# Sums of squares of the attention output from three bfloat16 parts instead of one float32 product, and placed behind the first output tile

## The chip, the cores and the metric

One Trainium2 chip, one core of it. The metric is the device time of one execution in microseconds (us), the median of the runs of a kernel. The kernel is written engine by engine, with a program of its own for each: TensorE (PE in the profile, with PEld for its weight loads), VectorE (DVE), ScalarE (ACT), GpSimd (POOL) and SyncE (SP). Each program runs in its written order and waits on semaphores.

## The reference, cut to what matters

A vision tower of one layer on 16 images of 36 tokens, 576 tokens in all, 256 channels, float32: patches are normalised and projected to tokens; then differential attention with 8 heads, then a mixture of 8 experts with a shared network. What the change touches is the normalisation of each head's output and its projection:

```python
attn = softmax(A1) - lam * softmax(A2)
O = jnp.einsum('bhqk,bhkd->bhqd', attn, V)
rms = jnp.sqrt(jnp.mean(O * O, axis=-1, keepdims=True) + EPS)
O = O / rms * rms_scale
O = O * (1.0 - LAMBDA_INIT)
O = O.transpose(0, 2, 1, 3).reshape(B, N, H * 2 * dh)
return jnp.einsum('bne,de->bnd', O, Wo)
```

For each head and token a mean of 256 squares is needed. Its inverse root scales the head's part of the output row.

## The kernel before, in words

**Units and steps.** The attention is cut in 16 units: a unit is one head and one half of the tokens (288), two units to a head. The programs of all engines go through steps s, written by hand: steps 0 to 3, a hardware loop of two rounds over steps 4 to 11, steps 12 to 14, and then an end written out singly. In step s TensorE projects queries and keys of unit s+1 (four products, `project` 0 to 3), transposes the attention matrix of unit s-1 (`attn_transpose`), applies it to the tokens (`attend`), multiplies part of the output weights, makes the scores of unit s+1 and the values of unit s-1. Each float32 product of this stage is three products of rounded parts (`mm3`, lines 404 to 407), so lines 405, 406 and 407 stand for most of TensorE's work.

**The sums of squares.** When the values of a unit are in PSUM, ScalarE copies them (`o_hi`, line 980) and squares them into `sq`, two channels to a pair. POOL adds the two squares of a pair into `sqs` (`add_squares`, line 1718; float32, 128 channels by 288 tokens). When both units of a head are there, TensorE sums `sqs` over its 128 partitions: `square_sums` (line 562) has one float32 product for each of the five token tiles (128, 128, 128, 128 and 64 tokens), with `sqs` as the weights and a column of ones as the moving operand, into columns 0 to 4 of PSUM bank 7 (line 559). The profile counts each such float32 product as two.

**Who uses the sums.** VectorE makes mean squares of them (`mean_squares`, line 1287, two instructions), POOL raises them to the power -1/2 (line 1739), and VectorE adds each output tile, scaled by that, to the rows `h` (`add_tile`, line 1272). The output tiles of a head (`output_tile`, line 570, six products each) lie in PSUM banks 6, 7, 6, 7, 6, by `F_BANK`. So the product of tile 1 (bank 7) waits until the mean squares have been read out of that bank (`dve_stat`), and that of tile 2 (bank 6) waits until tile 0 has been added (`dve_f`):

```python
elif t == 1:
    pe.wait_ge(dve_stat, hd + 1 + 2 * it)
else:
    pe.wait_ge(dve_f, 5 * hd + t - 1 + 10 * it)
```

**The order in an odd step** s from 3 to 13, for head (s-3)/2. TensorE: projections 0 and 1, the transposes, projection 2, the sums of squares, projection 3, attend, output tiles 0, 1 and 2, scores, values. VectorE (`step`, line 1306): subtract the row maxima of the scores (line 1247), mean squares, row sums of the exponentials (line 1252), add tile 0, reciprocals, add tile 1, scale by lambda, the lower parts of the attended tokens (`ax_lo`, line 1295), add tile 2, masks and maxima of the next scores, the lower parts of the values (`o_lo`, line 1302). POOL (`step`, line 1723): lower parts of the V weights and of the output weights (line 1670, 128x512 each), the power, the weighting of the exponentials (lines 1712 and 1716, which wait for VectorE's scaling by lambda), and the pair sums of the last unit (line 1720).

**In an even step** there are no sums. TensorE has output tiles 3 and 4, VectorE adds them ahead of reciprocals and scaling, and POOL first makes the lower parts of the query and key weights (line 1670, 128x1024).

**The end.** Heads 0 to 5 get their sums in steps 3 to 13. Head 6 gets them singly, ahead of `attend` of unit 14 (line 636). Head 7's come in two groups: tiles 0 and 1 (line 644) when unit 14 is there, and tiles 2 to 4 (line 667) when unit 15 is there; the norms of the next layer hang on these. `keep_busy` are products of ones that keep TensorE at work meanwhile.

Of the kernel before, what the change touches and what calls it, by code (L numbers as in the profile page):

```python
# [18 lines left out]
BF16 = mybir.dt.bfloat16  # L19
# [42 lines left out]
def build(nc, x, tokw, consts, pe_tab, g2, wqk, wv, wo, ident_d, masks, wg, tri_d, route_d, s12, s3, w12, w3, wexp, out):  # L62
    ctx = ExitStack()
    with ctx:
# [71 lines left out]
        with ExitStack() as second:  # L136
            hT = [sb(f"hT{i}", [P, DC, TOK], F32R, home=second) for i in range(2)]
            qkT = sb("qkT", [P, 4, HALF], home=second)
            qk_raw = sb("qk_raw", [P, 2, 4 * D], home=second)
            v_raw = sb("v_raw", [P, 2 * D], home=second)  # L140
            o_raw = sb("o_raw", [P, 2 * D], home=second)
            qks = [sb(f"qks{i}", [P, 2, 4 * D], F32R, home=second) for i in range(2)]
            vs = [sb(f"vs{i}", [P, 2, 2 * D], F32R, home=second) for i in range(2)]
            os_ = [sb(f"os{i}", [P, 2, 2 * D], F32R, home=second) for i in range(2)]
            xg = sb("xg", [GRP, 2 * GRPS, D], home=second)
            prob = sb("prob", [GRP, 2 * GRPS, GRP], home=second)
            masked = sb("masked", [GRP, 2 * GRPS, GRP], home=second)
            smax = sb("smax", [GRP, 2 * GRPS], home=second)
            ssum = sb("ssum", [GRP, 2 * GRPS], home=second)
            rsum = sb("rsum", [GRP, 2 * GRPS], home=second)  # L150
            attn = sb("attn", [GRP, GRPS, GRP], home=second)
            aT = sb("aT", [GRP, HALF], home=second)
            axT = [sb(f"axT{i}", [P, DC, HALF], F32R, home=second) for i in range(2)]
            oT = [sb(f"oT{i}", [P, 2, DC, TOK], F32R, home=second) for i in range(2)]
            sq = sb("sq", [P, DC, HALF], home=second)
            sqs = sb("sqs", [P, 2, TOK], home=second)


        h2T = [sb(f"h2T{i}", [P, DC, TOK], F32R) for i in range(2)]
# [79 lines left out]
        act_hi = sem("act_hi")  # L239
        act_o = sem("act_o")  # L240
        dve_o = sem("dve_o")
        pool_sq = sem("pool_sq")
        pe_stat = sem("pe_stat")
        dve_stat = sem("dve_stat")
# [67 lines left out]
        ld_12 = [sem(f"ld_12_{i}") for i in range(2)]  # L312
        ld_3 = [sem(f"ld_3_{i}") for i in range(2)]
        block = ctx.enter_context(nc.Block())

        def tcols(t):
            return slice(P * t, P * t + TROWS[t])
# [93 lines left out]
        def _(pe):  # L411
# [144 lines left out]

            def sum_squares(hd, t, bank):

                return nc.tensor.matmul(ps[0:TROWS[t], bank, t:t + 1], sqs[:, hd % 2, tcols(t)], ones[:, 0:1],  # L559
                                        start=True, stop=True)  # L560

            def square_sums(hd, it):
                pe.wait_ge(pool_sq, 2 * hd + 2 + 4 * it)
# [33 lines left out]
            def step(s, it=0):  # L597
# [4 lines left out]
                    attn_transpose(s, it)  # L602
                if s + 1 < UNITS:
                    project(s + 1, it, 2)
                if s % 2 == 1 and s >= 3:
                    square_sums((s - 3) // 2, it)
                if s + 1 < UNITS:
                    project(s + 1, it, 3)
                if 1 <= s <= UNITS:
                    attend(s - 1, it)  # L610
                if s >= 3:
                    if s % 2 == 1:
                        output_tiles((s - 3) // 2, it, (0, 1))
                    else:
                        output_tiles((s - 4) // 2, it, (3, 4))
                if s <= 2:
# [300 lines left out]
        def _(act):  # L917
# [62 lines left out]
            def o_hi(u, it, e):  # L980
# [2 lines left out]
                copy(oT[0][:, (u // 2) % 2, e, HALF * (u % 2):HALF * (u % 2) + HALF], ps[:, 2 + e, 0:HALF],  # L983
                     rms[:, e:e + 1]).then_inc(act_hi, 1)
                if u >= 1 and e == 0:
                    act.wait_ge(pool_sq, u + 4 * it)
                nc.scalar.activation(sq[:, e, :], ps[:, 2 + e, 0:HALF], ACT.Square).then_inc(act_o, 1)

            def step(s, it=0):
# [134 lines left out]
        def _(dve):  # L1124
# [152 lines left out]
            def add_tiles(hd, it, tiles):  # L1277

                for t in tiles:
# [4 lines left out]
                    dve.wait_ge(pe_f, 5 * hd + t + 1 + 10 * it)  # L1284
                    add_tile(t, F_BANK[t])

            def mean_squares(rows, cols, bank):

                c = 1.0 / (OUT_C * OUT_C)
# [16 lines left out]
            def step(s, it=0):  # L1306
                if 0 <= s < UNITS:
                    subtract_max(s, it)
                if s % 2 == 1 and s >= 3:
                    hd = (s - 3) // 2  # L1310
                    dve.wait_ge(pe_stat, hd + 1 + 2 * it)
                    if hd >= 1:
                        dve.wait_ge(pool_rinv, hd + 2 * it)
                    mean_squares(P, slice(0, 4), 7)
                    mean_squares(64, slice(4, 5), 7).then_inc(dve_stat, 1)
                hd, tiles = ((s - 3) // 2, [0, 1]) if s % 2 == 1 else ((s - 4) // 2, [3, 4])
                adding = s >= 3
                if 0 <= s < UNITS:
                    row_sum(s, it)
                if adding:  # L1320
                    add_tiles(hd, it, tiles[0:1])
                if 0 <= s < UNITS:
                    row_reciprocal(s, it)
                if adding:
                    add_tiles(hd, it, tiles[1:2])
                if 0 <= s < UNITS:
                    lambda_scale(s, it)
                if 1 <= s <= UNITS:
                    ax_lo(s - 1, it)
                if adding and s % 2 == 1:  # L1330
                    add_tiles(hd, it, [2])
                if s == 0:
# [77 lines left out]
            step(14)  # L1410

            subtract_max(15, 0)
            dve.wait_ge(pe_stat, 7)
            dve.wait_ge(pool_rinv, 6)
            mean_squares(P, slice(0, 4), 7)
# [6 lines left out]
            add_tiles(6, 0, (2, 3))  # L1422
            o_lo(14, 0, (0,))
            o_lo(14, 0, (1,))
            dve.wait_ge(pe_f, 35)
            add_tile(4, 4)

# [9 lines left out]
            for t in range(2):  # L1437
                dve.wait_ge(dve_f, 36 + t)
                row_stats(t)
                row_mean(t)  # L1440
            o_lo(15, 0)
            for t in range(2):
                normalise(t)
            dve.wait_ge(pe_stat, 9)
# [220 lines left out]
        def _(pool):  # L1665
# [51 lines left out]

            def add_squares(u, it):
                pool.wait_ge(act_o, 2 * u + 2 + 8 * it)
                G.tensor_tensor(sqs[:, (u // 2) % 2, HALF * (u % 2):HALF * (u % 2) + HALF], sq[:, 0, :], sq[:, 1, :],  # L1720
                                ALU.add).then_inc(pool_sq, 1)

            def step(s, it=0):
                if s % 2 == 0 and (s + 2) // 2 < HEADS:
# [143 lines left out]
```

## Time and profile before

| | us |
|---|---|
| median of 3 runs (lowest and highest) | 332.51 (330.89 to 332.9) |
| the profiled execution, its own time | 331.26 |
| its span, first to last instruction | 329.4 |
| TensorE busy in the span | 311.2 (94%) |
| VectorE busy | 197.0 (60%) |
| ScalarE busy | 137.1 (42%) |
| POOL busy | 148.4 (45%) |
| mean granted TensorE clock | 0.985 of full |

The span is one execution. The attention takes its first 60% or so, the experts the rest. Times below are from the span's start. A product's busy time is its stay in the pipeline, longer than the distance to the next one, so work on TensorE is read from start to start.

### The profile page before, as it was taken

The numbers are of one execution on the slowest core, as the hardware profiler recorded it, in microseconds if no ns is written. First come the engines' busy times: TensorE is split into PE (matmuls) and PEld (weight loads), VectorE is DVE, ScalarE is ACT, GpSimd is POOL, SyncE is SP. The second block draws the span as 40 slices with busy tenths as digits, with TensorE's granted clock in tenths as the row PEclk, the third lists the DMA queues.
The fourth block names the chain that finished last, engine by engine and source line by source line (L and its number), as shares of the span: only waits on it lengthen the run. The fifth ranks groups of instructions, "written<-read, shape, count | busy, mean of one in ns | idle before, by whom it ended". The sixth has DMA issues, their size and how long they took to land.

```text
span 329.4 us, 6413 instructions
## 1 busy us (share of the span) xinstructions
PE 311.2 (94%) x2232; PEld 283.7 (86%) x2232; DVE 197.0 (60%) x499; ACT 137.1 (42%) x333; POOL 148.4 (45%) x167
## 2 busy tenths in 40 slices
PE   7898989999999999999999999999589999999993
PEld 6888979999999999999999998989467777777982
DVE  2987686577665676656987658586234443332325
ACT  3752537656457555566455341323112332222210
POOL 2372427766666765666653835257001222222204
PEclk9999999999999999999999999799799999999998
DMA  7921795250703407041171000024212122210042
GB/s 250 306 90 56 224 290 217 51 215 2 263 2 99 166 0 263 0 152 48 28 308 50 0 3 0 34 96 154 72 34 66 49 64 66 65 50 32 32 146 72
DMA packets 17815, 33.88 MB, mean 103 GB/s; under 512 B 2780, under 2 KB 11548, under 8 KB 16764
## 3 DMA queue, kind: packets, MB, share of 16 engines
q1 hardware_dynamic: 16572, 30.24, 28.2%
q0 software_dynamic: 1216, 3.28, 2.9%
q8 instruction: 16, 0.26, 0.3%
q14 instruction: 11, 0.09, 0.1%
HBM read 26.94 MB, written 6.57 MB: 102 GB/s over the span
## 4 chain that ended last, share of the span: by engine, by line
PE 75%; DVE 9%; POOL 6%; issue 5%; DMA 3%; ACT 1%; SPq 1%; POOLq 0%; DVEq 0%
PE ps L405 13%; PE ps L788 12%; PE ps L407 11%; PE ps L406 11%; PE ps L811 6%; PE ps L536 6%; PE ps L507 4%; POOL slot_scratch L1791 3%; PE ps L559 3%; PE ps L415 2%; DMA region<-in_x 2%; PE ps L800 2%; PE ps L521 1%; PE ps L768 1%; DVE bns L1155 1%
## 5 line engine op out<-in xcount | busy, mean ns | idle before, releaser
L1796 POOL DMA_INDIRECT result_scratch<-yrow,slot x16 | 15.7, 984 | 64.8 <-DVE yrow L1614 64.8
L788 PE MATMUL ps<-we,xcol 128*128 x128 | 43.5, 464 | 0.9 <-DVE xcol L1591 0.9
L405 PE MATMUL ps<-hT,qks 128*128 128x288 f32 x128 | 39.8, 311 | 0.0
L406 PE MATMUL ps<-hT,qks 128*128 128x288 f32 x128 | 37.7, 294 | 0.0
L407 PE MATMUL ps<-hT,qks 128*128 128x288 f32 x128 | 37.7, 294 | 0.0
L1712 POOL TENSOR_TENSOR prob<-prob,rsum 108x648 f32<-108x648 f32 x15 | 19.1, 1271 | 35.5 <-DVE rsum L1262 35.4
L919 ACT ACTIVATE qkT<-ps 128x288 f32<-128x288 f32 x64 | 26.0, 410 | 21.0 <-PE ps L407 21.0
L919 ACT ACTIVATE oT<-ps,cst 128x288 fp32r<-128x288 f32 x32 | 16.0, 500 | 43.2 <-PE ps L407 43.2
L788 PEld LDWEIGHTS ps<-we,xcol 128*128 128x128 f32 x128 | 23.0, 193 | 8.8 <-issue 1.4
L1608 DVE TENSOR_TENSOR ehid<-ps,esil 128x352 f32<-128x352 f32 x16 | 8.4, 525 | 35.3 <-PE ps L788 25.1
L1274 DVE SCALAR_TENSOR_TENSOR hx<-ps,rinv,hx 128x256 f32<-128x256 f32 (+1 forms) x40 | 19.2, 480 | 15.3 <-PE ps L407 11.2
L1090 ACT ACTIVATE esil<-ps 128x352 f32<-128x352 f32 x16 | 7.4, 463 | 49.2 <-PE ps L788 49.2
L405 PE MATMUL ps<-os,oT 128*128 128x256 f32 (+1 forms) x80 | 24.4, 305 | 0.0
L405 PEld LDWEIGHTS ps<-hT,qks 128*128 128x128 f32 x128 | 24.1, 188 | 0.1
L406 PEld LDWEIGHTS ps<-hT,qks 128*128 128x128 f32 x128 | 24.1, 188 | 0.0
L407 PEld LDWEIGHTS ps<-hT,qks 128*128 128x128 f32 x128 | 24.0, 188 | 0.0
L811 PE MATMUL ps<-we,ehT 128*128 (+1 forms) x96 | 23.5, 381 | 0.0
L536 PE MATMUL ps<-aT,xg 108*128 108x108 f32 (+1 forms) x192 | 23.4, 272 | 0.0
L1670 POOL TENSOR_TENSOR qks<-qk_raw,qks 128x1024 fp32r<-128x1024 f32 (+1 forms) x8 | 21.5, 2684 | 3.9 <-ACT qks L919 3.9
L536 PEld LDWEIGHTS ps<-aT,xg 108*128 108x128 f32 (+1 forms) x192 | 23.0, 191 | 0.1
L1252 DVE TENSOR_REDUCE ssum<-prob 108x6 f32<-108x648 f32 x16 | 13.1, 821 | 16.4 <-ACT prob L973 16.4
L407 PE MATMUL ps<-os,oT 128*128 128x256 f32 (+1 forms) x80 | 22.4, 280 | 0.0
(191 smaller groups left out, 875.5 us busy)
## 6 DMA issues: line engine op xcount, KB each, us to landing
we<-in_wexp SPq DMA_DIRECT2D x8, 1088.0 KB, 5.8
qk_raw<-in_wqk SPq DMA_DIRECT2D x8, 512.0 KB, 7.0
slot_scratch<-zero SPq DMA_DIRECT2D x1, 2064.0 KB, 10.9
xrow<-slot_scratch SPq DMA_DIRECT2D x16, 129.0 KB, 2.1
v_raw<-in_wv SPq DMA_DIRECT2D x8, 256.0 KB, 2.7
o_raw<-in_wo SPq DMA_DIRECT2D x8, 256.0 KB, 3.5
region<-in_x SPq DMA_DIRECT2D x4, 384.0 KB, 6.4
r<-in_w SPq DMA_DIRECT2D x5, 256.0 KB, 2.9
```

Of the source, the lines that this page charges most:

```text
L405: nc.tensor.matmul(o, lhs[0], rhs[0], start=first, stop=False)
L406: nc.tensor.matmul(o, lhs[0], rhs[1], start=False, stop=False)
L407: return nc.tensor.matmul(o, lhs[1], rhs[0], start=False, stop=last)
L507: l = nc.tensor.matmul(ps[0:n, 4 + j, c], qkT[:, 2 * j, c], qkT[:, 2 * j + 1, c], start=True, stop=True)
L536: l = nc.tensor.matmul(ps[:, k, GRP * g:GRP * g + n], xg[0:n, GRPS * (u % 2) + g, P * k:P * k + P], aT[0:n, GRP * g:GRP * g + n], start=Tr ...
L788: l = nc.tensor.matmul(ps[:, 2 * i + j % 2, 0:HID], xcol[:, j % 2, k, :], we[:, bass.ds(e * EW + (2 * i + k) * HID, HID)], start=k == 0, s ...
L811: l = nc.tensor.matmul(ps[:, 6, 0:D], ehT[0:m, j % 2, c, :], we[0:m, bass.ds(e * EW + UPW + c * D, D)], start=c == 0, stop=c == HCH - 1)
L919: return nc.scalar.activation(o, i, ACT.Copy, scale=scale)
L1274: V.scalar_tensor_tensor(h[0:n, t, :], ps[0:n, bank, 0:D], rinv[0:n, t:t + 1], h[0:n, t, :], ALU.mult, ALU.add).then_inc(dve_f, 1)
L1670: return G.tensor_tensor(o, i, hi.bitcast(F32), ALU.subtract).then_inc(done, 1)
L1712: G.tensor_tensor(prob[:], prob[:], rsum[:, :].unsqueeze(2).broadcast_to([GRP, 2 * GRPS, GRP]), ALU.mult).then_inc(weighed, 1)
L1796: G.indirect_dma_start(ys_dram, bass.IndirectOffsetOnAxis(slot[:, j:j + 1], 0), yrow[:, j % 3, :], None, bounds_check=2 * TOK + SLOTS - 1) ...
```

## The change

Three things are changed together, and no DMA.

- TensorE sums bfloat16 numbers. `sqs` becomes three buffers. POOL writes the float32 sum of a pair into the first. A view of the upper 16 bits of each word, `sq_top`, is a bfloat16 number, read with a step of two elements. VectorE takes it away from the word and writes the rest to the second buffer, and once more for the third (`square_rest`); the three upper halves add up to the word. `sum_squares` then has three bfloat16 products to a tile, fifteen to a head, in place of five float32 ones.
- POOL's sum now reports to `pool_sum`, which ScalarE and VectorE wait for; the second rest reports to `pool_sq`, for which TensorE waits as before. From unit 4 on POOL also waits for the sums of two heads earlier (`pe_stat`) before it writes its buffer.
- Places in steps 3 to 13: on TensorE the sums move from ahead of projection 3 to between output tiles 0 and 1. On VectorE the rests of unit s-2 stand ahead of and behind the row sums of every step from 2 on; reciprocals and scaling then follow at once; mean squares stand behind them in odd steps; the adding of tiles stands behind the lower parts of the attended tokens. At the end the rests of units 13, 14 and 15 stand singly, and TensorE's order is as it was.

```diff
-            sqs = sb("sqs", [P, 2, TOK], home=second)
+            sqs = [sb(f"sqs{i}", [P, 2, TOK], home=second) for i in range(3)]
...
+        sq_top = [a[:, :, :].bitcast(BF16).rearrange("p a (n w) -> p a n w", w=2)[:, :, :, 1] for a in sqs]
...
-                return nc.tensor.matmul(ps[0:TROWS[t], bank, t:t + 1], sqs[:, hd % 2, tcols(t)], ones[:, 0:1],
-                                        start=True, stop=True)
+                for i in range(3):
+                    l = nc.tensor.matmul(ps[0:TROWS[t], bank, t:t + 1], sq_top[i][:, hd % 2, tcols(t)], onesb[:, 0:1],
+                                         start=i == 0, stop=i == 2)
+                return l
...
-                if s % 2 == 1 and s >= 3:
-                    square_sums((s - 3) // 2, it)
                 if s + 1 < UNITS:
                     project(s + 1, it, 3)
                 if 1 <= s <= UNITS:
                     attend(s - 1, it)
                 if s >= 3:
                     if s % 2 == 1:
-                        output_tiles((s - 3) // 2, it, (0, 1))
+                        output_tiles((s - 3) // 2, it, (0,))
+                        square_sums((s - 3) // 2, it)
+                        output_tiles((s - 3) // 2, it, (1,))
...
                 if u >= 1 and e == 0:
-                    act.wait_ge(pool_sq, u + 4 * it)
+                    act.wait_ge(pool_sum, u + 4 * it)
...
+            def square_rest(u, i, it):
+
+                p, c = (u // 2) % 2, slice(HALF * (u % 2), HALF * (u % 2) + HALF)
+                if i == 0:
+                    dve.wait_ge(pool_sum, u + 1 + 4 * it)
+                else:
+                    dve.wait_ge(sq_rest, u + 1 + 4 * it)
+                V.tensor_tensor(sqs[i + 1][:, p, c], sqs[i][:, p, c], sq_top[i][:, p, c],
+                                ALU.subtract).then_inc((sq_rest, pool_sq)[i], 1)
...
+                hd, tiles = ((s - 3) // 2, [0, 1]) if s % 2 == 1 else ((s - 4) // 2, [3, 4])
+                adding = s >= 3
+                if 0 <= s < UNITS:
+                    if s >= 2:
+                        square_rest(s - 2, 0, it)
+                    row_sum(s, it)
+                    if s >= 2:
+                        square_rest(s - 2, 1, it)
+                    row_reciprocal(s, it)
+                    lambda_scale(s, it)
                 if s % 2 == 1 and s >= 3:
-                    hd = (s - 3) // 2
                     dve.wait_ge(pe_stat, hd + 1 + 2 * it)
                     if hd >= 1:
                         dve.wait_ge(pool_rinv, hd + 2 * it)
                     mean_squares(P, slice(0, 4), 7)
                     mean_squares(64, slice(4, 5), 7).then_inc(dve_stat, 1)
-                hd, tiles = ((s - 3) // 2, [0, 1]) if s % 2 == 1 else ((s - 4) // 2, [3, 4])
-                adding = s >= 3
-                if 0 <= s < UNITS:
-                    row_sum(s, it)
-                if adding:
-                    add_tiles(hd, it, tiles[0:1])
-                if 0 <= s < UNITS:
-                    row_reciprocal(s, it)
-                if adding:
-                    add_tiles(hd, it, tiles[1:2])
-                if 0 <= s < UNITS:
-                    lambda_scale(s, it)
                 if 1 <= s <= UNITS:
                     ax_lo(s - 1, it)
+                if adding:
+                    add_tiles(hd, it, tiles)
...
             subtract_max(15, 0)
+            square_rest(13, 0, 0)
+            square_rest(13, 1, 0)
             dve.wait_ge(pe_stat, 7)
...
             o_lo(14, 0, (1,))
+            square_rest(14, 0, 0)
+            square_rest(14, 1, 0)
             dve.wait_ge(pe_f, 35)
             add_tile(4, 4)
...
             o_lo(15, 0)
+            square_rest(15, 0, 0)
+            square_rest(15, 1, 0)
             for t in range(2):
                 normalise(t)
             dve.wait_ge(pe_stat, 9)
...
                 pool.wait_ge(act_o, 2 * u + 2 + 8 * it)
-                G.tensor_tensor(sqs[:, (u // 2) % 2, HALF * (u % 2):HALF * (u % 2) + HALF], sq[:, 0, :], sq[:, 1, :],
-                                ALU.add).then_inc(pool_sq, 1)
+                if u >= 4:
+                    pool.wait_ge(pe_stat, u // 2 - 1 + 2 * it)
+                G.tensor_tensor(sqs[0][:, (u // 2) % 2, HALF * (u % 2):HALF * (u % 2) + HALF], sq[:, 0, :], sq[:, 1, :],
+                                ALU.add).then_inc(pool_sum, 1)
```

## Rows read from the trace of the kernel before

**Rows 1.** Busy time by stretch: length, busy of each engine, granted clock, DMA share, GB/s
```profile
60.00:173.00 113.00, 112.79 (x934) 111.20 (x933) 77.80 (x167) 63.99 (x151) 73.29 (x58) 1.00 0.33 116
```

**Rows 2.** Timeline of TensorE in step 7: start, us, engine, line, out<-in
```profile
101.94 1.15 PE L559 MATMUL ps<-ones,sqs 128*128 128x1 f32 x10
...
103.03 0.40 PE L405 MATMUL ps<-hT,qks 128*128 128x288 f32 x1
...
105.96 0.28 PE L405 MATMUL ps<-os,oT 128*128 128x256 f32 x1
...
106.70 0.39 PE L405 MATMUL ps<-os,oT 128*128 128x256 f32 x1
```

**Rows 3.** Timeline of VectorE and POOL in step 7, idle time before in brackets
```profile
100.73 1.11 DVE L1247 TENSOR_TENSOR prob<-masked,smax 108x648 f32<-108x648 f32 x1
...
101.11 1.86 POOL L1670 TENSOR_TENSOR vs<-v_raw,vs 128x512 fp32r<-128x512 f32 x1
...
102.93 1.28 POOL L1670 TENSOR_TENSOR os<-o_raw,os 128x512 fp32r<-128x512 f32 x1
...
103.13 0.22 DVE L1290 TENSOR_SCALAR ms<-ps 128x4 f32<-128x4 f32 x2 [1.29 <-PE ps L559]
...
103.28 0.81 DVE L1252 TENSOR_REDUCE ssum<-prob 108x6 f32<-108x648 f32 x1
...
104.17 1.17 POOL L1739 TENSOR_TENSOR rinv<-ms,mhalf 128x5 f32<-128x5 f32 x1
...
106.16 0.49 DVE L1274 SCALAR_TENSOR_TENSOR hx<-ps,rinv,hx 128x256 f32<-128x256 f32 x1 [2.08 <-PE ps L407]
```

**Rows 4.** Timeline of the only bfloat16 products, those of the routing
```profile
213.37 0.22 PE L735 MATMUL ps<-both,onesb 128*128 128x8 bf16 x3
...
213.45 0.17 PE L735 MATMUL ps<-both,trib 128*128 128x8 bf16 x1
```

**Rows 5.** Timeline of VectorE, POOL and TensorE's loads in step 13
```profile
162.76 1.32 POOL L1670 TENSOR_TENSOR os<-o_raw,os 128x512 fp32r<-128x512 f32 x1
...
162.99 1.37 DVE L1377 TENSOR_TENSOR w3s<-r,w3s 64x256 fp32r<-64x256 f32 x1
...
165.03 0.21 DVE L1290 TENSOR_SCALAR ms<-ps 128x4 f32<-128x4 f32 x2
...
165.91 0.83 DVE L1252 TENSOR_REDUCE ssum<-prob 108x6 f32<-108x648 f32 x1 [0.67 <-ACT prob L973]
...
167.19 0.19 PEld L405 LDWEIGHTS ps<-os,oT 128*128 128x128 f32 x1 [0.21 <-DVE hx L1274]
```

**Rows 6.** A group of VectorE by line and shape: busy us, mean ns
```profile
L1557 DVE TENSOR_TENSOR hh<-hraw,hh 128x288 fp32r<-128x288 f32 x10 | 4.6, 456 | 7.0 <-ACT hh L919 7.0
```

**Rows 7.** Timeline of the end of the attention, heads 6 and 7
```profile
181.74 1.86 POOL L1670 TENSOR_TENSOR vs<-v_raw,vs 128x512 fp32r<-128x512 f32 x1
...
182.24 1.16 PE L559 MATMUL ps<-ones,sqs 128*128 128x1 f32 x10
...
191.03 0.80 POOL L1720 TENSOR_TENSOR sqs<-sq 128x288 f32<-128x288 f32 x1 [2.58 <-ACT sq L987]
...
191.88 0.60 PE L559 MATMUL ps<-ones,sqs 128*128 128x1 f32 x4
...
198.17 0.88 DVE L1394 TENSOR_SCALAR hx<-hx,mv,rstd 128x256 f32<-128x256 f32 x2
...
198.63 0.81 PE L559 MATMUL ps<-ones,sqs 128*128 128x1 f32 x6
...
199.48 0.22 DVE L1290 TENSOR_SCALAR ms<-ps 128x2 f32<-128x2 f32 x2 [0.43 <-PE ps L559]
```

**Rows 8.** Waits of TensorE's weight loads: us in total, times, longest
```profile
PEld ps L405 <- DVE axT L1295: 0.7, 4, 0.2
```

**Rows 9.** Busy time by stretch, as rows 1, around a wait of TensorE
```profile
232.00:234.00 2.00, 0.00 (x0) 0.01 (x1) 0.00 (x0) 0.00 (x0) 0.00 (x0) 1.00 0.60 161
234.00:236.00 2.00, 1.69 (x6) 1.32 (x7) 1.28 (x4) 0.00 (x0) 0.00 (x0) 0.50 0.12 38
```

More of the change, by code:

```diff
@@ L241, in build @@
         dve_o = sem("dve_o")
+        pool_sum = sem("pool_sum")
+        sq_rest = sem("sq_rest")
         pool_sq = sem("pool_sq")
```

## Prediction

> **What bounds the kernel now.** I read first the busy time by stretch: from 60 to 173 us, the steps in which the sums lie, TensorE is at work for 112.79 of 113 us, at the full clock [rows 1]. A step there lasts as long as TensorE's own work, VectorE and POOL are busy two thirds of it, and whatever makes TensorE wait is added in full. Second, the timeline of one odd step, on TensorE and then on VectorE and POOL, to see how far from late each of them is [rows 2, 3]. Step 7 stands for steps 3 to 11. Third, step 13 and the end of the attention, where the order differs [rows 5, 7].
>
> **What the products save.** Ten passes of the five float32 products run from 101.94 to 103.03, 1.09 us, or 0.109 a pass; the product behind them lasts 0.40 where one behind its like lasts 0.28, so the sums cost 1.2 us a head [rows 2]. For bfloat16 the trace has only the routing products, with packed weights: three follow in 0.08, 0.027 each [rows 4]. Fifteen at that pace take 0.40; at the pace of a float32 pass they take 1.64. I take 0.5, near the rows of the same type, with something for the three loads of 64 columns. On TensorE alone 0.7 us a head is saved.
>
> The Trainium skill (TensorE: Matmul & The Clock Gate, section Weight-path perf modes) says that weights other than float32 are loaded several at a time when there are 128 of them, and that the columns may lie packed or with a step. By it the step of two costs nothing and the sum below stands; no row here has such a step, and if it costs what float32 does, the third rival holds.
>
> **What the rests cost.** A rest is a VectorE subtraction with both inputs in SBUF, 288 elements. The nearest row is one of the same size, 0.456 [rows 6]. But such an instruction and POOL's take turns. A subtraction on VectorE that should be short starts at 162.99 under a POOL subtraction that ends at 164.08, lasts 1.37, and ends 0.28 behind it; and POOL's 512 elements take 1.86 when they start under VectorE's subtraction of 100.73 to 101.84, against 1.28 alone [rows 3, 5]. So a rest that meets POOL at work waits for the end of that instruction and then runs some 0.3. Bounds: 0.3 to 0.456, plus at most the POOL instruction ahead.
>
> Step 7, worked through: the first rest is issued at 101.84 and waits for POOL's V weights, until 102.97; it ends at 103.27. POOL's output weights follow until 104.4. The row sum runs beside, 103.28 to 104.09. The second rest waits until 104.4 and ends at 104.7; TensorE knows it at 104.76. TensorE, with the sums gone from their place, ends output tile 0 at 105.96 - 1.2 = 104.76. Nothing is waited for, but with no margin.
>
> **What the new place costs.** This is the main term. The sums start at 104.76 and take 0.5. The mean squares start 0.1 behind the sums (103.03 to 103.13) and take 0.22; then the power, 1.17; then the adding of tile 0, 0.49 [rows 2, 3]. These are 1.88, and with three hand-overs I take 2.05. Step 13 shows this very chain: mean squares start at 165.03, and TensorE, idle for the last 0.21, starts tile 2 at 167.19, 2.16 later, with the adding held for a moment by the row sum of 165.91 [rows 5]. Both ends are thus 1.88 and 2.16. Tile 1 waits for the mean squares and tile 2 for the whole chain, because each needs the bank. Before, projection 3, attend, tile 0 and tile 1 lay between sums and tile 2, 4.76 us from 101.94 to 106.70; now only tile 1 does, some 0.75. So tile 2 starts at 104.76 + 0.5 + 0.1 + 2.05 = 107.41 instead of 106.70: each odd step is 0.7 longer, with the saving taken in. Five of them (steps 3 to 11): +3.6. POOL's weighting, queued behind the power, starts no later than before, since the scaling by lambda no longer stands behind tile 1; VectorE's `ax_lo` stands behind the mean squares, but values come only after tile 2 and the scores.
>
> **Step 13.** VectorE is late here, as it first splits weights of the next stage: its row sum starts only at 165.91 and lasts 0.83 [rows 5]. The second rest comes behind it and ends at about 167.1, TensorE can start at 167.15. It would arrive at 166.98 (167.19 less its wait) - 0.7 for tile 1 - 1.2 = 165.1 and idles for 2 us. Tile 2: 167.15 + 2.65 = 169.8 instead of 167.19, +2.6.
>
> **Even steps.** In four places TensorE waits for `ax_lo`, 0.7 us in all [rows 8]. The adding of two tiles leaves the place ahead of it, two times 0.49; the second rest and a later row sum come in, together about 0.8. I take the waits as gone, -0.7; bounds 0 and -0.7, as nothing else is waited for there.
>
> **The end.** Head 6: POOL's V weights, 181.74 to 183.60, hold the first rest; it ends at 183.9, the second at 184.4; the sums end at 184.95 instead of 183.33 (182.24 plus 1.09): +1.6 [rows 7]. Head 7, first group: the sums started when POOL's sum ended, 191.83; two rests of 0.456 and hand-overs now lie between, +1.0, less 0.25 for six products instead of four passes: +0.75. Second group: likewise +1.0 at 198.63, and the two normalisations of 198.17, 0.88 long, which lay under the sums, now follow the rests and stand ahead of the mean squares, so these start at about 200.4 instead of 199.48: +0.9. Bounds for the end: 2.2, if the first rest slips in ahead of POOL, to 4.3, if every rest meets a POOL instruction.
>
> **Sum.** 3.6 + 2.6 - 0.7 + 1.6 + 0.75 + 0.9 = 8.8 us (2.6%). The span goes from 329.4 to 338.2, the profiled execution's own time from 331.26 to 340.1. It lies 1.25 below the median of the runs, 332.51, so the median goes to 341.3. What follows the attention only shifts.
>
> **Rivals.** All times as medians.
>
> *The covers hold.* The rests do not wait for POOL and VectorE is in time in step 13. Then step 13 costs 0.7 like the others and head 6 only 0.6: 8.8 - 1.9 - 1.0 = +5.9, 338.4. For it: rows 5 show the turns for float32 inputs alone, and here one input has 16 bits. Against it: in step 13 it is the row sum, not a lock, that is late. The Trainium skill (SBUF — State Buffer, section Who interferes with whom) names two SBUF inputs against a GpSimd instruction that reads SBUF as the case that blocks, without regard to type. That speaks for the forecast, and rows 3 and 5 agree for float32. 18%.
>
> *The clock falls too.* TensorE would idle for 2 us in step 13 and 2.3 us at head 6, and a sum has one column. After a wait that held it idle from 232 to 234 us the granted clock was 0.50 in the next 2 us, 1.2 GHz instead of 2.4 [rows 9]. At half clock 2 to 3 us of work take about 1.5 longer; two or three such places give +3 to +4.5, 345. Against it: nothing in the attention lies at half clock now. 15%.
>
> *The loads are slow.* If a load with a step goes at float32 pace, fifteen take 1.64 instead of 0.5: 1.14 for each of seven heads and some 0.8 for head 7, +8.8, 350.1. For it: no row has a step. 12%.
>
> *Faster.* Only TensorE's own work counts and the chain of sums, mean squares, power and adding hides: 0.7 for each of seven heads, 0.6 for head 7 and the 0.7 of the even steps, -6.2, 326.3. Its place is the wait of tile 2, and it decides if the chain behind the sums is shorter than tile 1, 0.75. Against it: the power alone is 1.17 [rows 3]. 5%.
>
> **How the numbers follow.** The forecast has 50%: its own range is 338.5 to 344.5. The range 336 to 349 takes in the first two rivals and leaves the slow loads and the faster case out, 17%. A measurement here tells about 1%, 3.3 us, from no change. Slower by over 1% are the forecast and three rivals, less a little for covers that hold better than I think: 0.90; 0.05 within 1%, 0.05 faster.
>
> **What would show it.** Right: in odd steps TensorE idle about 0.4 ahead of tile 1 behind mean squares and about 1 us ahead of tile 2 behind the adding of tile 0; the fifteen bfloat16 products in about 0.5; an idle stretch of 2 us in step 13 and at head 6, ended by a rest on VectorE; rests of over 0.8 us where POOL works. Wrong: no wait ahead of tile 2, loads of 0.1 us each, a clock below 1.00 before 200 us, or a span under 335.

## The result, and the profile after

The changed kernel takes 347.02 us (median of 4 runs, 345.9 to 348.07) beside 332.58 for the kernel before: the ratio is 1.0444, 95% interval 1.0389 to 1.05. It is slower, as forecast, by 14.4 us instead of 8.8: beyond the forecast's own range, 338.5 to 344.5, and inside the wider one, 336 to 349. The profiled execution took 347.95 us with a span of 346.1; its mean granted clock is 0.951 instead of 0.985.

Busy time by stretch of the changed kernel, with the columns of [rows 1]: first the stretch that TensorE filled to 112.79 us before, then stretches behind step 13 and in head 6.

```profile
60.00:173.00 113.00, 104.54 (x899) 102.61 (x897) 83.93 (x174) 61.42 (x146) 77.19 (x53) 0.98 0.26 98
...
176.00:178.00 2.00, 1.78 (x8) 1.78 (x9) 0.65 (x3) 0.00 (x0) 1.76 (x2) 0.50 0.92 387
...
180.00:182.00 2.00, 2.00 (x10) 2.00 (x10) 1.69 (x3) 0.58 (x2) 0.00 (x0) 0.50 0.00 0
182.00:184.00 2.00, 2.00 (x16) 2.00 (x15) 0.96 (x3) 1.42 (x4) 0.39 (x1) 0.90 0.00 0
196.00:198.00 2.00, 2.00 (x22) 1.97 (x21) 1.30 (x5) 0.00 (x0) 1.07 (x1) 0.51 0.00 0
...
202.00:204.00 2.00, 2.00 (x16) 2.00 (x15) 1.75 (x5) 0.00 (x0) 0.00 (x0) 0.78 0.00 0
```

TensorE now idles 8.5 us in the same 113. The column ahead of the DMA share is the granted clock, which stood at 1.00 up to 200 us in the kernel before; now it shows 0.50, half clock, behind step 13 and again in head 6. Step 7 has it too, from 110.6 to 114.1.

TensorE's waits, in us, times and longest:

```profile
PE ps L409 <- DVE hx L1280: 6.0, 6, 1.4
PE ps L564 <- DVE sqs L1300: 6.0, 4, 2.2
...
PE ps L409 <- DVE ms L1306: 2.2, 6, 0.4
```

The first is tile 2 behind the adding of tile 0, the second the sums behind the second rest, the third tile 1 behind the mean squares. In the kernel before, TensorE's loads waited for the adding of a tile three times, 0.2 us at most; [rows 5] show one of them.

Step 7, timeline of TensorE, then VectorE, then POOL, as [rows 2, 3]:

```profile
107.11 0.64 PE L564 MATMUL ps<-onesb,sqs 128*128 128x1 bf16 x15
108.11 0.38 PE L409 MATMUL ps<-os,oT 128*128 128x256 f32 x1 [0.36 <-DVE ms L1306]
...
110.05 0.39 PE L409 MATMUL ps<-os,oT 128*128 128x256 f32 x1 [0.97 <-DVE hx L1280]
...
103.07 1.11 DVE L1253 TENSOR_TENSOR prob<-masked,smax 108x648 f32<-108x648 f32 x1
104.10 0.45 DVE L1300 TENSOR_TENSOR sqs<-sqs 128x288 f32<-128x288 f32 x1
...
106.30 0.45 DVE L1300 TENSOR_TENSOR sqs<-sqs 128x288 f32<-128x288 f32 x1
...
106.88 1.04 DVE L1268 TENSOR_SCALAR rsum<-rsum,nlam 108x3 f32<-108x3 f32 x1
107.84 0.21 DVE L1306 TENSOR_SCALAR ms<-ps 128x4 f32<-128x4 f32 x2
...
109.51 0.88 DVE L1280 SCALAR_TENSOR_TENSOR hx<-ps,rinv,hx 128x256 f32<-128x256 f32 x2 [0.73 <-POOL rinv L1762]
...
103.44 2.25 POOL L1691 TENSOR_TENSOR vs<-v_raw,vs 128x512 fp32r<-128x512 f32 x1
105.64 2.26 POOL L1691 TENSOR_TENSOR os<-o_raw,os 128x512 fp32r<-128x512 f32 x1
108.21 1.18 POOL L1762 TENSOR_TENSOR rinv<-ms,mhalf 128x5 f32<-128x5 f32 x1 [0.31 <-DVE ms L1306]
```

The chain can be read down the rows: sums 107.11, mean squares 107.84, power 108.21, adding 109.51, tile 2 110.05. It is 2.94 long; the forecast had 2.65. The rests last 0.45 and wait for nobody: it is POOL whose two subtractions grow, from 1.86 and 1.28 [rows 3] to 2.25 and 2.26, and VectorE's own scaling by lambda, 1.04, which ends when POOL's second subtraction does.

Step 13 (the first four rows) and head 6 (the last three), as [rows 5, 7]:

```profile
172.24 0.83 DVE L1258 TENSOR_REDUCE ssum<-prob 108x6 f32<-108x648 f32 x1 [0.44 <-ACT prob L979]
172.99 0.45 DVE L1300 TENSOR_TENSOR sqs<-sqs 128x288 f32<-128x288 f32 x1
...
173.50 0.64 PE L564 MATMUL ps<-onesb,sqs 128*128 128x1 bf16 x15 [1.87 <-DVE sqs L1300]
...
176.22 0.58 PE L409 MATMUL ps<-os,oT 128*128 128x256 f32 x1 [0.81 <-DVE hx L1280]
...
193.28 2.22 POOL L1691 TENSOR_TENSOR vs<-v_raw,vs 128x512 fp32r<-128x512 f32 x1
...
193.93 1.89 DVE L1300 TENSOR_TENSOR sqs<-sqs 128x288 f32<-128x288 f32 x2
...
195.88 0.71 PE L564 MATMUL ps<-onesb,sqs 128*128 128x1 bf16 x15 [2.19 <-DVE sqs L1300]
```

TensorE idles where it was to idle, some 2 us each time. In step 13 the rest comes behind a late row sum; at head 6 the pair of rests takes 1.89 beside POOL's subtraction. The product of tile 2 at 176.22 lasts 0.58 instead of 0.39: half clock has begun.

**One measure for all runs.** POOL makes one pair sum a step, so the distance from one to the next is the length of a step. Up to the pair sum of unit 1 the executions shown below differ by as much as 3.4 us, in steps that the edits hardly touch, so I count from there to the first transposes of the next layer: 141.50 us in the kernel before. Worked out from the starts of these rows in each trace, less the same of the kernel before (us; even: six steps together; head 7 in two groups; an asterisk marks half clock in the step):

```
kernel            s3     s5     s7     s9     s11   even   s13    head6  head7       sum
changed          +0.75  +1.52  +2.58* +1.28  +0.99 -1.74  +5.53* +4.34* +0.69 +0.68 +16.62
changed again    +0.76  +1.51  +0.98  +2.87* +0.97 -1.77  +4.30* +2.87* +0.70 +0.73 +13.92
filled, 2 places +0.76  +3.09* +0.98  +1.26  +1.00 -1.74  +2.71  +1.60  +0.69 +0.66 +11.01
filled, all      +0.76  +1.51  +0.97  +1.28  +0.99 -1.72  +2.70  +1.57  +0.70 +0.66  +9.42
place alone      +1.23  +2.40* +3.05* +1.65  +3.06* -1.69 +3.58* -0.30  -0.04 +0.00 +12.94
parts alone      +1.23  +4.34* +4.22* +4.34* +1.24 +0.81  +5.97* +1.58  +0.69 +0.68 +25.10
parts, overfull  +2.37  +2.45  +2.36  +2.45  +2.37 +0.76  +5.68  +1.67  +0.69 +0.74 +21.54
parts, filled    +1.27  +1.35  +1.27  +1.33  +1.27 +0.79  +3.19  +1.71  +0.69 +0.67 +13.54
scores moved     -0.32  +0.42  -0.10  +0.18  -0.08 -1.87  +2.83* +3.08* +0.70 +0.67  +5.51
turn, head 6     +0.76  +3.07* +0.96  +1.28  +0.97 -1.73  +5.44* +3.53* +0.69 +0.68 +15.65
even order only  -0.01  +0.00  +0.00  +0.01  +0.00 -1.56  +0.00  -0.23  +0.00 +0.00  -1.79
hybrid           -0.34  +0.42  -0.13  +0.19  -0.13 -1.74  +0.01  -0.24  +0.00 +0.00  -1.96
hybrid, values   -1.47  -1.31  -1.38  -1.31  -1.37 +1.64  +0.03  -0.28  +0.01 +0.01  -5.43
```

### The profile page after: what moved, and what is told of

Its sections match the earlier page's. It is cut to its first block, busy times and chain, and to the rows that moved or that the text cites. A ratio compares the mean times of both kernels' runs of the same rounds, so it can differ in the third digit from the quotient of the medians.

```text
span 346.1 us, 6538 instructions
## 1 busy us (share of the span) xinstructions
PE 316.6 (91%) x2272; PEld 288.9 (83%) x2272; DVE 214.4 (62%) x531; ACT 136.5 (39%) x333; POOL 157.7 (46%) x167
## 4 chain that ended last, share of the span: by engine, by line
PE 67%; DVE 13%; POOL 8%; issue 6%; ACT 3%; DMA 2%; SPq 0%; POOLq 0%; DVEq 0%; ACTq 0%
PE ps L409 13%; PE ps L794 11%; PE ps L411 11%; PE ps L410 11%; PE ps L817 6%; PE ps L511 5%; PE ps L540 3%; POOL rinv L1762 2%; DMA region<-in_x 2%; PE ps L806 2%; DVE sqs L1300 1%; DVE hx L1280 1%; POOL os L1691 1%; DVE ssum L1258 1%; POOL rstd L1700 1%
## 5 line engine op out<-in xcount | busy, mean ns | idle before, releaser
L409 PE MATMUL ps<-os,oT 128*128 128x256 f32 (+1 forms) x80 | 26.2, 327 | 8.2 <-DVE hx L1280 6.0
L1743 POOL TENSOR_TENSOR sqs<-sq 128x288 f32<-128x288 f32 x16 | 12.9, 807 | 38.0 <-ACT sq L993 37.9
L1280 DVE SCALAR_TENSOR_TENSOR hx<-ps,rinv,hx 128x256 f32<-128x256 f32 (+1 forms) x40 | 18.1, 478 | 14.9 <-PE ps L411 8.6
L1691 POOL TENSOR_TENSOR qks<-qk_raw,qks 128x1024 fp32r<-128x1024 f32 (+1 forms) x8 | 23.7, 2958 | 3.9 <-ACT qks L925 3.9
L540 PE MATMUL ps<-aT,xg 108*128 108x108 f32 (+1 forms) x192 | 24.7, 281 | 0.0
L540 PEld LDWEIGHTS ps<-aT,xg 108*128 108x128 f32 (+1 forms) x192 | 24.2, 200 | 0.1
L409 PEld LDWEIGHTS ps<-os,oT 128*128 128x128 f32 (+1 forms) x80 | 15.4, 192 | 9.9 <-DVE hx L1280 7.2
```

Of the source, the lines that this page charges most:

```text
L409: nc.tensor.matmul(o, lhs[0], rhs[0], start=first, stop=False)
L540: l = nc.tensor.matmul(ps[:, k, GRP * g:GRP * g + n], xg[0:n, GRPS * (u % 2) + g, P * k:P * k + P], aT[0:n, GRP * g:GRP * g + n], start=Tr ...
L1280: V.scalar_tensor_tensor(h[0:n, t, :], ps[0:n, bank, 0:D], rinv[0:n, t:t + 1], h[0:n, t, :], ALU.mult, ALU.add).then_inc(dve_f, 1)
L1691: return G.tensor_tensor(o, i, hi.bitcast(F32), ALU.subtract).then_inc(done, 1)
```

## The experiments

The theories: (1) the chain behind the sums has lost its cover and rests come late in step 13 and at head 6, as forecast, and the idle stretches lower the clock on top; (2) the clock is a bystander, and the extra time is a longer chain; (3) the rests and their turns with POOL are the cost, not the place.

**Idle time filled.** Products of ones keep TensorE at work in its waits; no wait is shorter by it. First in step 13 and at head 6 only, then in the odd steps too:

```diff
                         output_tiles((s - 3) // 2, it, (0,))
+                        if s == 13:
+                            keep_busy(9, 7)
                         square_sums((s - 3) // 2, it)
+                        keep_busy(2, 2)
                         output_tiles((s - 3) // 2, it, (1,))
+                        keep_busy(4, 2)
...
-            keep_busy(8, 0)
+            keep_busy(18, 0)
             square_sums(6, 0)
```

> The changed kernel with idle time filled in two places only: nine products of ones ahead of the sums of step 13, and eighteen in place of eight ahead of head 6's sums. No wait is shorter by it. Theory 1 (TensorE's idle stretches of 2 us lower its clock for some 7 us behind them): the granted clock stays at 1.00 from 175 to 205 us, the place where the products fill is not longer, and the median falls by about 6 us, to 340 to 342. Theory 2 (all of the extra time is a longer chain of waits and VectorE and POOL holding each other up; the clock is a bystander): no change, 346 to 348, or slower by the products that overrun the wait.

> As the kernel with filled idle time in step 13 and at head 6, and in every odd step two products of ones between the sums and tile 1 and four between tile 1 and tile 2, about as long as TensorE waits there. Theory 1 (idle stretches lower the clock): the half clock of step 7 goes too, another 1 to 2 us, so 339 to 341, and nothing in the attention lies below 1.00. Theory 2 (the chain alone): as slow as the changed kernel or up to 1 us a step slower, 347 to 352.

Measured: 343.98 us (342.68 to 347.35), ratio 1.0354 (1.0274 to 1.0433), and 343.65 (341.86 to 344.3), ratio 1.0306 (1.0253 to 1.036). Both fall less than expected in the median, but the steps answer clearly. In the table step 13 goes from +5.53 to +2.7, head 6 from +4.34 to +1.6, and step 5, at half clock in the first of the two kernels, from +3.09 to +1.51 when it is filled too. At full clock the odd steps, step 13 and head 6 are the same within 0.03 in the four profiles of the changed and the filled kernels. Two stretches of the fully filled kernel, with the clock at 1.00:

```profile
60.00:173.00 113.00, 111.93 (x981) 110.60 (x980) 85.78 (x178) 61.36 (x145) 79.39 (x55) 1.00 0.27 94
173.00:205.00 32.00, 31.00 (x287) 30.30 (x287) 23.61 (x52) 13.26 (x33) 15.60 (x15) 1.00 0.23 91
```

So theory 2 falls: with every wait still there, the half clock goes and 4.5 to 7.2 us of the counted stretch with it. That the medians gained only 1.4 (beside the run below) to 3.4 us is explained in part: the filled kernel's profiled execution lost 2.8 us more than the changed one's ahead of unit 1, and 0.8 behind the counted stretch. Whether all its executions start so late stays open.

**The changed kernel again**, on the chip of the parts alone, the turn at head 6 and the hybrid.

> The changed kernel once more, on the same chip as the runs beside it, for a second profile. Theory 1: the same idle stretches, with half clock behind those of step 13 and of head 6 and behind one or two of the odd steps, not always the same ones; the steps without half clock as long as in the first profile within 0.3 us; median 345.5 to 348.

345.06 us (344.33 to 345.38), ratio 1.039 (1.0359 to 1.042), a little under the range. Half clock now stands in step 9 and not in step 7, and at step 13 and head 6 it is shorter than the first time: 1.6 and 1.3 us dear against the filled kernel, where it was 2.8 each. One kernel, one order, other places and lengths: this part of the time is not the same in every execution.

**The place alone.** One float32 product a tile again, on the first buffer, no rests, everything else where the change put it:

```diff
-                for i in range(3):
-                    l = nc.tensor.matmul(..., sq_top[i][:, hd % 2, tcols(t)], onesb[:, 0:1], ...)
+                return nc.tensor.matmul(..., sqs[0][:, hd % 2, tcols(t)], ones[:, 0:1], ...)
...
-                pe.wait_ge(pool_sq, 2 * hd + 2 + 4 * it)
+                pe.wait_ge(pool_sum, 2 * hd + 2 + 4 * it)
...
-                        square_rest(s - 2, 0, it)
```

> The new places alone: the sums are one float32 product a tile again, no rests are made, and all instructions that are left stay where the change put them. Theory 1 (the place is the main term): the five products take 1.1 us in the chain instead of 0.6, so an odd step is 1.3 to 1.5 longer than in the kernel before, step 13 and heads 6 and 7 lose their waits for the rests, even steps save 0.7: 8 minus 0.7 makes +7, 339 to 341, more if the waits of the odd steps lower the clock, and no 2 us of idle time ahead of the sums of step 13. Theory 3 (the rests and their turns with POOL are the cost, not the place): within 2 us of the kernel before, 332 to 335.

345.57 us (345.25 to 347.82), ratio 1.0401 (1.0342 to 1.046). The two odd steps at full clock are 1.23 and 1.65 longer, near the sum expected for them; the other four have half clock, which I had only named as "more", so the figure missed by 5. Heads 6 and 7 lose their cost with the rests (-0.30 to 0.00). The place alone is thus about as dear as the whole change, though by half clock in more places; and theory 3 is wrong for steps 3 to 11: in steps 3 and 9, at full clock in both kernels, the changed one, with its rests, is the shorter (+0.75 and +1.28).

**The scores as cover.**

```diff
                         square_sums((s - 3) // 2, it)
+                        if s + 1 < UNITS:
+                            scores(s + 1, it)
                         output_tiles((s - 3) // 2, it, (1,))
...
-                if s + 1 < UNITS:
+                if s + 1 < UNITS and (s < 3 or s % 2 == 0):
                     scores(s + 1, it)
```

> The changed kernel with one thing moved: in odd steps the scores of the next unit stand between the sums and tile 1 instead of behind tile 2, so that the chain of sums, mean squares, power and adding has work to lie under. Theory 1 (the chain behind the sums is the main term): the waits ahead of tiles 1 and 2 go, 1 to 1.4 us in each of six steps, and the half clock of step 7 with them; the idle stretches ahead of the sums of step 13 and at head 6 stay: 338 to 341. Theory 3 (the rests are the cost): 345 to 347.

339.16 us (338.93 to 339.65), ratio 1.0187 (1.0142 to 1.0232). The five odd steps fall from about +1.1 each at full clock to +0.02 on average, and none has half clock. Step 13 and head 6 keep their idle stretch ahead of the sums, and half clock with it. This is theory 1 in both halves.

**The parts alone.** The sums ahead of projection 3 again, mean squares and adding as before, the two rests behind the subtraction of the maxima:

```diff
                     project(s + 1, it, 2)
+                if s % 2 == 1 and s >= 3:
+                    square_sums((s - 3) // 2, it)
...
+                if 2 <= s < UNITS:
+                    square_rest(s - 2, 0, it)
+                    square_rest(s - 2, 1, it)
                 if s % 2 == 1 and s >= 3:
                     mean_squares(P, slice(0, 4), 7)
```

> The three bfloat16 parts without the new places: the sums stand ahead of projection 3 again and VectorE's mean squares and adding where they were before the change; the two rests stand together behind the subtraction of the row maxima, at the end as in the changed kernel. Theory 1 (the place behind tile 0 is the main term): in an odd step TensorE waits some 0.9 us for the second rest and saves 0.6 in the products, the chain behind the sums lies under projection 3 and two tiles, so the loop of steps 4 to 11 is at most 1.5 us longer than in the kernel before, against 5 in the changed one; step 13 and heads 6 and 7 keep their waits, 4 to 6 with the clock: 337 to 340. Theory 3 (the rests and their turns with POOL are the cost): the loop stays as long as in the changed kernel, 344 to 347.

358.5 us (three executions, 356.56 to 359.3; a fourth took 363.99), ratio 1.0786 (1.0743 to 1.0829): neither theory had this, it is the slowest kernel of all. Its even steps have VectorE's old order and the rests on top, +0.81 in place of -1.74. Step 7 of it, VectorE, POOL and TensorE, and busy time by stretch behind the sums:

```profile
109.00 1.89 DVE L1300 TENSOR_TENSOR sqs<-sqs 128x288 f32<-128x288 f32 x2
...
108.35 2.22 POOL L1695 TENSOR_TENSOR vs<-v_raw,vs 128x512 fp32r<-128x512 f32 x1
...
110.95 0.64 PE L564 MATMUL ps<-onesb,sqs 128*128 128x1 bf16 x15 [1.61 <-DVE sqs L1300]
```

```profile
112.00:114.00 2.00, 2.00 (x12) 2.00 (x11) 0.58 (x1) 0.41 (x1) 1.18 (x2) 0.54 0.56 183
...
116.00:118.00 2.00, 2.00 (x12) 2.00 (x11) 0.61 (x3) 0.67 (x1) 0.00 (x0) 0.50 0.98 395
```

Back to back the rests do lose a turn to POOL, 1.89 for the two, and TensorE waits 1.6 us for them in each odd step from 3 to 11. Behind that wait the clock was at half in steps 5, 7 and 9, 3.0 us dear each (4.3 against 1.24 in steps 3 and 11, which waited as long). Two runs then filled the waits, the first with too much:

```diff
+                    if s >= 5:
+                        pe.wait_ge(dve_f, 5 * ((s - 3) // 2) + 10 * it)
+                    keep_busy(28 if s == 13 else 13, 7)
                     square_sums((s - 3) // 2, it)
...
-                    keep_busy(28 if s == 13 else 13, 7)
+                    keep_busy(15 if s == 13 else 7, 7)
```

> The kernel with the three parts at the old places, which was 26.8 us slower than the one before, with TensorE's waits ahead of the sums filled by products of ones: 13 in each odd step, 28 in step 13, 18 at head 6. If half clock behind each wait of 1.6 us is what made it so slow: no step from 60 to 220 us at half clock, an odd step 1.2 to 1.6 longer than before instead of 4.3 (as step 11 of that kernel, which had no half clock, 1.24), 343 to 347. If it is VectorE's and POOL's order that makes the steps long: 356 to 360 as without the products.

355.5 us (353.38 to 357.26), ratio 1.0731 (1.0677 to 1.0785). Missed, by a mistake of mine: the profile counts a product of ones as two passes, I had taken a pass for a product, and the filling overran each wait by 1.1 us (2.37 against 1.27 in step 3 of the next run).

> The kernel with the parts at the old places and filled waits, the filling now cut to the length of the waits: a product of ones takes 0.22 us there (26 passes from 107.97 to 110.86), so 7 in each odd step for 1.6 us, 15 in step 13 for 3.5, 18 at head 6; 13 had overrun each wait by 1.3. If the chain and the waits alone are left, an odd step is 1.1 to 1.3 us longer than before (2.4 less 1.3), the clock stays at 1.00, and the time is 345 to 349. If the products of ones did not take the half clock's place but some other delay stays, an odd step is longer than 1.6.

346.57 us (345.75 to 349.35), ratio 1.0411 (1.0366 to 1.0455). No step at half clock, every odd step 1.27 to 1.35 longer. So the parts alone cost 1.3 a step for the uncovered rests, and the other 11.6 us of the counted stretch (25.10 less 13.54) were the clock. In this light the new place is the better half of a bargain: it gives the rests time and exposes the chain instead.

**The turn at head 6.** POOL begins its V weights there only behind the rests:

```diff
+            pool.wait_ge(pool_sq, 14)
             pool.wait_ge(hi_v, HEADS)
             lo(vs[1][:, 1, :], v_raw[:], vs[0][:, 1, :], lo_v)
```

> The changed kernel with one order enforced: POOL begins the last subtraction for V weights only when the rests of unit 13 are done, so that the first rest of head 6 doesn't meet POOL at work. Nothing else is moved. If the rest of 1.4 us at head 6 is a turn lost to POOL: both rests take 0.45, TensorE's wait at head 6 goes from 2.4 to 1.4 us, and the median falls by 1 to 3.5 us (the upper end if the clock no longer falls there), 343.5 to 346. If it is long for another reason, the rest stays at 1.4 and the time at 347.

346.58 us (344.44 to 348.82), ratio 1.0439 (1.0394 to 1.0484). The median shows nothing. The timeline does: the pair of rests takes 0.94 instead of 1.89, and TensorE's wait is 1.24 instead of 2.19.

```profile
193.48 0.94 DVE L1300 TENSOR_TENSOR sqs<-sqs 128x288 f32<-128x288 f32 x2
...
194.48 0.64 PE L564 MATMUL ps<-onesb,sqs 128*128 128x1 bf16 x15 [1.24 <-DVE sqs L1300]
```

The long rest was a turn lost to POOL. But the clock fell behind the shorter wait as well, and head 6 is +3.53 all the same (+2.87 and +4.34 in the two profiles without this edit).

**What is left of the idea.** Three kernels. In the first, the one before with the even steps' new order on VectorE and nothing else:

```diff
+                late = s % 2 == 0
...
-                if adding:
+                if adding and not late:
                     add_tiles(hd, it, tiles[0:1])
...
                     ax_lo(s - 1, it)
+                if adding and late:
+                    add_tiles(hd, it, tiles)
```

> The kernel before with one part of the change alone: in even steps VectorE makes reciprocals, scaling and the lower parts of the attended tokens first and adds tiles 3 and 4 behind them. Sums, rests and odd steps are those of before. In the hybrid kernel and in the changed one every even step is 0.2 to 0.35 us shorter than in the kernel before. If that comes from this order alone, six even steps give 1.5 to 2, the whole gain of the hybrid kernel: 330 to 331, ratio 0.994 to 0.996. If it comes with the rests or the new odd steps, no change: 332.

329.42 us (328.67 to 332.34), ratio 0.9937 (0.9909 to 0.9964). The second is a hybrid: parts, place and scores as cover in steps 3 to 11, the float32 sums at their old places for the last three heads.

```diff
+                if s == 13:
+                    square_sums(5, it, False)
...
-                    if s >= 2:
+                    if 2 <= s < 12:
                         square_rest(s - 2, 0, it)
...
-            square_sums(6, 0)
+            square_sums(6, 0, False)
```

> What the runs so far point to: in steps 3 to 11 the three bfloat16 parts, the sums behind tile 0 and the scores of the next unit between sums and tile 1; in step 13 and for heads 6 and 7 the float32 sums at their places of before, with no rests. Theory 1 (chain uncovered, rests late at three places, idle time lowers the clock; all three are gone here): the loop is 1 to 2 us shorter than in the kernel before, the rest as before: 330 to 332, ratio 0.993 to 1.000. Theory 3 (the rests cost in themselves): 334 to 337.

330.31 us (329.28 to 331.62), ratio 0.9952 (0.9923 to 0.9981), faster than the kernel before, but by the even steps alone (-1.74; its odd steps come to 0.01 together), so the first kernel has all of its gain. The third takes the values ahead of tile 2:

```diff
+                if 3 <= s < 13 and s % 2 == 1:
+                    values(s - 1, it)
                 if s >= 3 and s % 2 == 1:
                     output_tiles((s - 3) // 2, it, (2,))
...
+                first = 3 <= s < 13 and s % 2 == 1
+                if first:
+                    row_max(s + 1, it)
                 if adding and s % 2 == 1:
                     add_tiles(hd, it, [2])
```

> The hybrid kernel with one thing more in the odd steps 3 to 11: the values stand ahead of tile 2 on TensorE, and the masks of the next scores ahead of the adding of tile 2 on VectorE, so that all of the chain behind the sums lies under work. If the 0.3 to 0.8 us that TensorE still waits ahead of tile 2 is what ate the saving of the bfloat16 products, five steps give 0.4 each, 2 us: 328 to 329, ratio 0.987 to 0.992. If the masks or the adding come late by it, TensorE waits elsewhere and it is as the hybrid or slower: 330 to 332.

326.75 us (325.18 to 328.46), ratio 0.9847 (0.9808 to 0.9886): the best of all. Its step 7 on TensorE, and the stretch of [rows 1]:

```profile
103.67 0.64 PE L564 MATMUL ps<-onesb,sqs 128*128 128x1 bf16 x15
104.24 1.29 PE L511 MATMUL ps<-qkT 128*108 128x108 f32 x12
105.34 0.37 PE L409 MATMUL ps<-os,oT 128*128 128x256 f32 x1
...
106.12 0.29 PE L409 MATMUL ps<-axT,vs 128*128 128x288 f32 x1
...
107.71 0.28 PE L409 MATMUL ps<-os,oT 128*128 128x256 f32 x1
```

```profile
60.00:173.00 113.00, 112.99 (x999) 112.37 (x998) 97.22 (x191) 67.75 (x160) 77.75 (x59) 1.00 0.33 120
```

From sums to tile 2 there are now 4.04 us, all work, and no wait in brackets. Against the even order alone it is 3.6 us shorter in the counted stretch, 0.73 a head, a little more than the 0.6 (1.2 less 0.57) that the bfloat16 products save on TensorE. How much of it the move of values and masks has by itself was not separated.

## Why the prediction was right in direction and short in size

- **Products.** Forecast 0.5, measured 0.57 from start to next start (103.67 to 104.24). The slow loads are out. The Trainium skill (TensorE: Matmul & The Clock Gate, section Weight-path perf modes) names packed and stepped columns alike for its fast load of weights; the trace agrees, as 0.57 for fifteen is 0.038 each, against 0.027 with packed weights [rows 4] and 0.109 for a float32 pass.
- **Chain and odd steps.** Forecast 2.65 and +3.6 for five steps. At full clock (the filled kernel) they are +0.76, +1.51, +0.97, +1.28 and +0.99, +5.5 together. The chain was short-sized: in step 7 the power starts 0.31 behind the mean squares by its own idle time and the rest is in hand-overs of that kind, 2.94 in all. Over the five steps it is 2.76 to 3.37, 3.02 on average; the 0.37 above the forecast, five times, are the 1.9.
- **Rests.** That they wait for POOL in each step was wrong: both last 0.45 in step 7 and POOL's subtractions grow. The second pair is the clean one, as POOL's of 103.44 began under VectorE's subtraction of 103.07: POOL's of 105.64 is 0.66 under way when the rest of 106.30 starts, and takes 2.26, where the place alone, without rests, has 1.27 in the same step. A turn was lost where two rests follow one another, at head 6. The Trainium skill (SBUF — State Buffer, section Who interferes with whom) says that the instruction issued first blocks the other; by these rows POOL's subtraction of 105.64 stood ahead, and it was the one that grew, while the rest took 0.45. The two differ there, and the rows decide.
- **Even steps.** Forecast -0.7, with a bound at -0.7; measured -1.7. The bound was too tight, and the run with this order alone shows the gain to be its own, -1.56: 0.24 to 0.30 in each of the six steps, where [rows 8] list four waits. That nothing else was waited for there was wrong.
- **Step 13, head 6, head 7.** Forecast +2.6, +1.6, +0.75 and +0.9; at full clock +2.70, +1.57, +0.70 and +0.66.
- **Sum.** Forecast +8.8, at full clock +9.42: errors of +1.9 and -1.0 in the loop cancel in part.
- **The clock.** This is the step that failed. The forecast priced the idle stretches of step 13 and head 6 by their own length and put the half clock behind them at nothing. The rival had the place, and a price of 1.5 us a place, but only 15%, because "nothing in the attention lies at half clock now". That was no evidence: before the change TensorE hardly idled there. The forecast's own sign of being wrong, a clock below 1.00 before 200 us, came true in three places. Measured, the clock cost 1.3 to 1.6 us a place in one profile and 1.6 to 2.8 in the other, at three places each: +4.5 and +7.2. The dearer places are those where it lasted longer: from 196.0 to 202.9 at head 6 for 2.8, from 110.6 to 114.1 in step 7 for 1.6. The rival's 345 is what the second measurement shows, 345.06; the first has 347.02.

The evidence for that rival was misread as well. [Rows 9] cut off the start of the wait: it is 3.50 us long, from 230.52 to 234.02, and not the 2 us that the prediction took it for.

```profile
234.02 0.66 PE L768 MATMUL ps<-ident,xrow 128*128 128x128 f32 x2 [3.50 <-DMA xrow<-slot_scratch]
```

Shorter waits in that trace, of 1.34 us up to 13.03 and 1.42 us up to 43.72, were followed by 1.00. And from about 210.1 to 213.5 the clock was at 0.50 with no wait of TensorE behind 204.63; most of its products from 206.14 on had eight columns. So that trace showed that the clock can fall, and left open whether it would behind 2 us: the price belonged into the sum with a chance, and its size could only be measured.

## What to carry to other kernels

Price an idle stretch that a change opens on a busy TensorE twice: its own length, and half clock behind it, times a chance, and read the whole length of the wait from which that chance is taken. Here some waits of 1.6 us were followed by half clock and others were not. Where the wait can't go, products of ones in it gave the second part back here. A result moved closer to its users needs other work between it and them: count the hand-overs of the chain, and look for work without a part in it (scores and values here). And try the pieces of a change alone: the order in even steps, a side line of this one, was faster by itself, and the fastest kernel has the parts, with their chain covered.

## What was not expected of the hardware

- Waits of 1.6 us, one in each odd step from 3 to 11 of the parts alone, were followed by half clock in three of five places, 3.0 us dear each; a wait of 1.94 at head 6 of the same kernel was not. The changed kernel had it in step 7 in one execution and in step 9 in another; in the first, step 11 kept full clock with the same waits as step 7 (0.34 and 0.98 beside 0.36 and 0.97).
- In the place alone the clock fell in step 5 at 88.4, behind a wait of only 0.41 us that followed the float32 sums, products of one column from 86.79 on.
- Two engines that share: VectorE's scaling by lambda, 0.22 long in step 7 of the kernel before, took 1.04 beside POOL's subtraction in step 7 of the changed one, more than the two rests together. In the place alone, without rests, it takes 0.23 there.
